# Turned probabilities written directly from a second score product in an attention stage of a four-stage fp32 kernel

## What was changed

The third stage is written anew and without loops. For each group the 128x1024 score product is still made and reduced, but only its maximum for each query is kept. The maxima, split in two parts and negated, are turned to rows and stand as two more rows under the turned queries, against two rows of ones under the turned keys. A second product then gives, for 128 keys and 512 queries, the transposed logits with the maximum taken off; ScalarE takes their exponential, with the mask as a bias for each key, and writes the turned probabilities, which go into the values product as they are. The sums for the softmax come from GpSimd, which adds two tiles of 128 keys and then two such pairs, and from a product of each such sum with ones. Keys and queries are turned unsplit, split on ScalarE and VectorE, and laid under one another by DMA from SBUF to SBUF. Cut to the added lines (the lines taken out are in the listing above):

```diff
+    SPLIT = 3 * DH
+    DEEP = SPLIT + 2
...
+    RING = 4
+    PAIRS, QUADS = MT // 2, MT // 4
+    UNITS = [
+        [("S", 1, 0), ("S", 1, 1), ("S", 1, 2)],
+        [("K", 2, 0), ("S", 1, 3), ("S", 1, 4)],
+        [("Q", 2, 0), ("S", 1, 5), ("S", 1, 6)],
+        [("S", 1, 7), ("S", 1, 8), ("S", 1, 9)],
+        [("S", 1, 10), ("S", 1, 11)],
+        [("M", 1, 0), ("S", 1, 12), ("S", 1, 13)],
+        [("T", -1, 0), ("S", 1, 14), ("S", 1, 15)],
+        [("M", 1, 1)],
+    ]
+    FIRST = -2
+    TOTALS = {7: 0, 12: 1}
...
+    def tile(G, kt):
+        return G * MT + kt
+    def logit_slot(G, kt, e):
+        n = tile(G, kt) * GH + e
         return n % 2, n // 2
+    def exps(G, kt):
+        return logit_slot(G, kt, GH - 1)[1] + 1
...
+        kh, kl = sb("kh", [P, M], F32R), sb("kl", [P, M], F32R)
+        qh, ql = sb("qh", [P, S], F32R), sb("ql", [P, S], F32R)
+        kT = [sb(f"kT{i}", [P, GH, M], F32R) for i in range(3)]
+        qT = [sb(f"qT{i}", [P, GH, S], F32R) for i in range(3)]
+        plain = [sb(f"plain{i}", [P, M]) for i in range(2)]
+        top = [sb(f"top{i}", [P, GH, QT]) for i in range(2)]
+        ml = [sb(f"ml{i}", [P, QT, P], F32R) for i in range(2)]
+        pT = [sb(f"pT{i}", [P, GH, S]) for i in range(RING)]
+        ps = [sb(f"ps{i}", [P, GH, S]) for i in range(2)]
+        quad = sb("quad", [P, GH, S])
+        pvs, sms, o = sb("pvs", [P, S]), sb("sms", [P, S]), sb("o", [P, QT, GD])
+        rden = sb("rden", [P, QT, GH])
...
+        st = [es.enter_context(nc.psum_tensor(f"c_st{i}", [P, S], F32)) for i in range(2)]
+        pv = es.enter_context(nc.psum_tensor("c_pv", [P, S], F32))
+        sm = es.enter_context(nc.psum_tensor("c_sm", [P, S], F32))
...
+            def pack_keys(X):
+                i, n = place["K", X, 0]
+                sp.wait_ge(kh_done, X + 1)
+                for e in range(GH):
+                    own = slice(e * DH, (e + 1) * DH)
+                    for part in range(2):
+                        sp.dma_start(kT[X % 3][part * DH:(part + 1) * DH, e, :].bitcast(F32), kh[own, :].bitcast(F32)
+                                     ).then_inc(k_packed[X % 3], 16)
+                sp.wait_ge(slot_free[i], n + 1)
+                for e in range(GH):
+                    sp.dma_start(kT[X % 3][2 * DH:3 * DH, e, :].bitcast(F32),
+                                 kl[e * DH:(e + 1) * DH, :].bitcast(F32)).then_inc(k_packed[X % 3], 16)
...
+            for G in range(FIRST, N + 1):
+                if 0 <= G + 1 < N:
+                    load_v(G + 1)
+                if G % 2 and 0 <= (G + 3) // 2 < batches:
+                    load_mask((G + 3) // 2)
+                if G + 2 < N:
+                    pack_keys(G + 2)
+                if G + 4 < N:
+                    load_k(G + 4)
+                if G + 2 < N:
+                    pack_queries(G + 2)
+                if G % 2 == 0 and 2 <= (G + 4) // 2 < batches:
+                    load_x((G + 4) // 2)
+                if G >= 1:
+                    store(G - 1)
+                if 1 <= G + 1 < N:
+                    load_out(G + 1)
...
+            def add_pair(G, j):
+                c = tile(G, 2 * j + 1)
+                pool.wait_ge(st_free[1], exps(G, 2 * j + 1))
+                wait(pool, quad_done, (G * PAIRS + j) // 2)
+                nc.gpsimd.tensor_tensor(ps[j % 2][:, :, :], pT[(c - 1) % RING][:, :, :], pT[c % RING][:, :, :], ALU.add
+                                        ).then_inc(ps_done, 1)
+            def add_quad(G, j):
+                pool.wait_ge(ps_done, G * PAIRS + 2 * j + 2)
+                wait(pool, sums_done, G * QUADS + j)
+                nc.gpsimd.tensor_tensor(quad[:, :, :], ps[0][:, :, :], ps[1][:, :, :], ALU.add).then_inc(quad_done, 1)
...
+            for G in range(N):
+                for j in range(PAIRS):
+                    add_pair(G, j)
+                    if j % 2:
+                        add_quad(G, j // 2)
+                if G % 2 and (G + 3) // 2 < batches:
+                    root((G + 3) // 2)
...
+            def turn_keys(X):
+                pe.wait_ge(k_loaded[X % 2], (X // 2) * 16 + 16)
+                out, full = acquire(("K", X, 0))
                 for m in range(MT):
+                    mm = nc.tensor.transpose(out[:, m * P:(m + 1) * P], k_in[X % 2][:, m, :], ident[:, :])
+                mm.then_inc(full, 1)
...
+            def scores(X, s):
+                if s == 0:
+                    pe.wait_ge(k_packed[X % 3], (X // 3 + 1) * (3 * GH * 16))
+                    pe.wait_ge(q_packed[X % 3], (X // 3 + 1) * (3 * GH * 16))
+                out, full = acquire(("S", X, s))
+                e, t = s // QT, s % QT
+                for n in range(2):
+                    mm = nc.tensor.matmul(out[:, n * 512:(n + 1) * 512], qT[X % 3][0:SPLIT, e, t * P:(t + 1) * P],
+                                          kT[X % 3][0:SPLIT, e, n * 512:(n + 1) * 512], start=True, stop=True)
+                mm.then_inc(full, 1)
+            def turn_maxima(X, i):
+                pe.wait_ge(m_ready, X * 2 + i + 1)
+                out, full = acquire(("M", X, i))
+                for t in range(QT):
+                    mm = nc.tensor.transpose(out[:, t * P:(t + 1) * P].bitcast(F32R), ml[i][:, t, :], identr[:, :])
+                mm.then_inc(full, 1)
+            def turn_back(X):
+                pe.wait_ge(copied, X * 2 + 2)
+                out, full = acquire(("T", X, 0))
+                for part, src in enumerate((pvs, sms)):
                     for t in range(QT):
+                        mm = nc.tensor.transpose(out[:, part * S + t * P:part * S + (t + 1) * P],
+                                                 src[:, t * P:(t + 1) * P], ident[:, :])
+                mm.then_inc(full, 1)
...
+            def logits(G, kt, e):
+                i, n = logit_slot(G, kt, e)
+                if kt == 0 and e % 2 == 0:
+                    pe.wait_ge(m_rows, G * 2 + e // 2 + 1)
+                elif kt == 0:
+                    j, turned = place["M", G, e // 2]
+                    pe.wait_ge(slot_free[j], turned + 1)
+                wait(pe, st_free[i], n)
+                nc.tensor.matmul(st[i][:, :], kT[G % 3][0:DEEP, e, kt * P:(kt + 1) * P], qT[G % 3][0:DEEP, e, :],
+                                 start=True, stop=True).then_inc(st_full[i], 1)
+            def weighted_values(G, kt):
+                pe.wait_ge(st_free[1], exps(G, kt))
+                if kt == 0:
+                    pe.wait_ge(v_loaded[G % 2], (G // 2) * 16 + 16)
+                    wait(pe, copied, G * 2 - 1)
                 for e in range(GH):
+                    mm = nc.tensor.matmul(pv[e * DH:(e + 1) * DH, :], v[G % 2][:, kt, e * DH:(e + 1) * DH],
+                                          pT[tile(G, kt) % RING][:, e, :], start=(kt == 0), stop=(kt == MT - 1))
+                mm.then_inc(pv_step, 1)
+            def totals(G, j):
+                pe.wait_ge(quad_done, G * QUADS + j + 1)
+                if j == 0:
+                    wait(pe, copied, G * 2)
+                for e in range(GH):
+                    mm = nc.tensor.matmul(sm[e * DH:(e + 1) * DH, :], ones[:, :], quad[:, e, :],
+                                          start=(j == 0), stop=(j == QUADS - 1))
+                mm.then_inc(sums_done, 1)
...
+            for G in range(FIRST, N + 1):
+                for kt in range(MT):
+                    todo = units(G, kt)
+                    if 0 <= G < N:
+                        logits(G, kt, 0)
+                        logits(G, kt, 1)
+                    if todo:
+                        shared(todo[0])
+                    if 0 <= G < N:
+                        logits(G, kt, 2)
+                        logits(G, kt, 3)
+                    if kt and 0 <= G < N:
+                        weighted_values(G, kt - 1)
+                    if not kt and 0 <= G - 1:
+                        weighted_values(G - 1, MT - 1)
+                    if totals_at(G, kt):
+                        totals(*totals_at(G, kt))
+                    for unit in todo[1:]:
+                        shared(unit)
...
+            def keys_high(X):
+                src = filled(("K", X, 0))
+                if X:
+                    act.wait_ge(k_packed[(X - 1) % 3], ((X - 1) // 3 + 1) * (3 * GH * 16))
+                nc.scalar.copy(kh[:, :], src[:, :]).then_inc(kh_done, 1)
...
+            def maxima_rows(X, i):
+                src = filled(("M", X, i))
+                nc.scalar.copy(qT[X % 3][SPLIT:DEEP, 2 * i, :], src[0:2, 0:S]).then_inc(m_rows, 1)
+                act.wait_ge(m_rows, X * 2 + i + 1)
+                j, _ = place["M", X, i]
+                nc.scalar.copy(qT[X % 3][SPLIT:DEEP, 2 * i + 1, :], src[64:66, 0:S]).then_inc(slot_free[j], 1)
+            def exponent(G, kt, e):
+                i, n = logit_slot(G, kt, e)
+                c = tile(G, kt)
+                if e == 0:
+                    if kt == 0:
```

(251 more changed lines are left out.)

243 lines of the change are left out of this document (86 added, 157 removed).

## What the kernel has to compute

```python
x = x + attn16(layernorm(x), ctx)          # stage 1
x = x + ternary_ffn(layernorm(x))          # stage 2
Q = split_heads(layernorm(x)) * 32 ** -0.5 # stage 3
K, V = split_heads(ctx[..., :256]), split_heads(ctx[..., 256:])
logits = einsum("bhqd,bhkd->bhqk", Q, K) + b[0] - 1e30 * (1 - mask)
x = x + einsum("bhqk,bhkd->bhqd", softmax(logits), V)
x = x + gelu_ffn(layernorm(x))             # stage 4
```

## Baseline

| what | value |
|---|---|
| measured runs | 4023.27, 4024.56, 4026.35 us |
| profiled execution: span, first to last instruction | 4025.9 us, 1.3 us above the median of the runs (no time of its own is listed beside the span) |
| TensorE, busy | 3578.4 us (89%) |
| VectorE, busy | 2690.7 us (67%) |
| ScalarE, busy | 1979.8 us (49%) |
| GpSimd, busy | 1130.4 us (28%) |
| mean granted clock of TensorE | 0.954 |
| DMA | 136.79 MB, mean 34 GB/s |

### Profiler output for the unedited kernel

How to read it: one execution, slowest core, us unless ns; L and a number is a source line. 1 busy time by engine, 2 the same in 40 slices (tenths; PEclk the granted TensorE clock), 3 DMA queues, 4 the chain that set the end, 5 groups by cost and what they waited for, 6 DMA issues and landing times. The chain is left out here.

```text
span 4025.9 us, 69761 instructions
## 1 busy us (share of the span) xinstructions
PE 3578.4 (89%) x24306; PEld 2733.1 (68%) x24306; DVE 2690.7 (67%) x5148; ACT 1979.8 (49%) x3242; POOL 1130.4 (28%) x976
## 2 busy tenths in 40 slices
PE   7999999999999999999999999997454999999788
PEld 6777777777777777777777777775233666666577
DVE  5765767566566666657666666664786888888644
ACT  3444445344444434434444444443344888878422
POOL 3322322323233232323323323321012232232122
PEclk8999999999999999999999999999697999999899
DMA  2000001001000100100110010000112111111111
GB/s 77 23 29 29 18 29 35 14 23 39 29 15 29 35 23 14 43 25 14 38 34 15 14 43 24 14 24 22 62 47 84 33 53 42 57 52 37 44 42 32
DMA packets 173395, 136.79 MB, mean 34 GB/s; under 512 B 7136, under 2 KB 163168, under 8 KB 173152
## 3 DMA queue, kind: packets, MB, share of 16 engines
q1 hardware_dynamic: 173152, 133.62, 10.7%
HBM read 116.82 MB, written 16.78 MB: 33 GB/s over the span
## 5 line engine op out<-in xcount | busy, mean ns | idle before, releaser
L719 DVE CUSTOM_DVE_ANT_0 a_scored<-a_slot,a_zero 128x1024 f32<-128x1024 f32 x512 | 626.6, 1224 | 668.1 <-PE a_slot L489 652.3
L640 ACT ACTIVATE a_probs<-a_scored,a_bias 128x1024 f32<-128x1024 f32 x512 | 591.1, 1154 | 487.6 <-DVE a_bias L723 487.0
L500 PE MATMUL a_tb<-a_ident,a_probs 128*128 128x128 f32 x4096 | 559.9, 279 | 88.9 <-DVE a_pt L729 76.8
L500 PEld LDWEIGHTS a_tb<-a_ident,a_probs 128*128 128x128 f32 x4096 | 488.9, 144 | 182.0 <-DVE a_pt L729 88.1
L516 PE MATMUL a_pv<-a_pt,a_v 128*64 128x256 f32 x4096 | 531.1, 397 | 2.7 <-issue 2.7
L343 POOL TENSOR_SCALAR a_kst<-a_k_raw 128x1024 fp32r<-128x1024 f32 x128 | 132.2, 1051 | 1240.8 <-ACT a_k_raw L622 1240.8
L646 ACT COPY a_pt<-a_tb 128x512 f32<-128x512 f32 x512 | 298.8, 584 | 221.4 <-PE a_tb L500 219.7
L516 PEld LDWEIGHTS a_pv<-a_pt,a_v 128*64 128x64 f32 x4096 | 274.4, 139 | 162.5 <-issue 66.6
L729 DVE COPY a_pt<-a_tb 128x512 f32<-128x512 f32 x512 | 348.8, 681 | 40.3 <-PE a_tb L500 40.3
L1751 DVE CUSTOM_DVE_ANT_0 c_masked<-c_slot,c_penalty 128x1024 f32<-128x1024 f32 x256 | 312.6, 1221 | 32.1 <-PE c_slot L1590 28.0
L1669 ACT ACTIVATE c_probs<-c_masked,c_shift 128x1024 f32<-128x1024 f32 x256 | 295.1, 1153 | 46.0 <-DVE c_shift L1751 45.2
(11 more groups left out here) (222 smaller groups left out, 7261.5 us busy)
## 6 DMA issues: line engine op xcount, KB each, us to landing
a_ctx_in<-in_ctx SPq DMA_DIRECT2D x32, 512.0 KB, 4.8
a_wk_raw<-in_L_xattn_Wkv SPq DMA_DIRECT2D x64, 256.0 KB, 2.7
a_wv_raw<-in_L_xattn_Wkv SPq DMA_DIRECT2D x32, 512.0 KB, 3.7
a_wq_raw<-in_L_xattn_Wq SPq DMA_DIRECT2D x64, 128.0 KB, 2.4
c_k_in<-in_ctx SPq DMA_DIRECT2D x16, 512.0 KB, 4.3
c_v<-in_ctx SPq DMA_DIRECT2D x16, 512.0 KB, 3.9
a_xn<-in_x SPq DMA_DIRECT2D x8, 512.0 KB, 4.3
a_xo<-in_x SPq DMA_DIRECT2D x8, 512.0 KB, 4.1
```

The lines of the kernel that those rows point to most:

```text
L500: mm = nc.tensor.transpose(tb[k][:, j * P:(j + 1) * P], p[s % 2][:, m:m + P], ident[:, :])
L640: nc.scalar.activation(p[s % 2][:, :], scored[s % 2][:, :], ACT.Exp, bias=bias[:, s:s + 1], scale=SCALE, accum_out=dsum[:, s:s + 1]).then_ ...
L719: nc.vector.tensor_tensor_reduce(scored[s % 2][:, :], src[:, :], zero[:, 0:1].to_broadcast([P, M]), 1.0, LEAST, ALU.add, ALU.max, rowmax[: ...
```

## Forecast, written ahead of the run

The third stage was taken as bound by TensorE and the order of its work; 15 groups of 35 us plus 75 us make 600 us against 690, 90 less, 80 kept: 3945 us, range 3885 to 4010.

## On the chip

New time over old: 1.0199, so slower.

The kernel with the change takes 4102.74 us (median of 4 runs, 4101.4 to 4111.68); the kernel before took 4025.45 us on the same chip (4 runs). The ratio is 1.0199, 95% interval 1.0184 to 1.0213: slower by 77 us.

A forecast was written before the change was run, and what follows sets the result against it.

The forecast's parts named there:

- forecast of 600 us: Third stage: 15 groups of 35 us plus 75 us make 600 us, against 690 before.
- filling and draining: Third stage's start (first group's scores run alone) and end (pair, quad, ones, turn back): about 75 us beside 15 groups.
- What the change removes: Third stage: eight transposes a step leave TensorE, about 13 us a group, with the ScalarE and VectorE copies emptying them.
- TensorE's work at 31 us a group: Third stage: TensorE's sum falls from 41.7 to about 31 us a group after transposes leave and second products come.
- GpSimd's additions: Third stage, GpSimd: six additions of 2048 columns a group at 4.6 us each, 28 us.
- 35 us a group: Third stage: four engines' sums of 31, 28, 26 and 28 us are near one another; with waits, 35 us a group.
- that of the logits for exponentials: Third stage: logits have two buffers, so two of a tile's four products wait for exponentials; no separate size given.
- The way to slower that was named: Third stage: product, exponential, addition, reduction wait in turn; tile 5.3 us, group 42.4, stage 711, kernel 4045; slower 0.10.

## Review

### Why the prediction was wrong

The forecast was 3945 us, 80 us faster; measured were 4102.74 us, 77 us slower (ratio 1.0199). The main cause: two small results that a group hands on at its end stood in queues behind long work, and while they were awaited TensorE, whose work the change had cut, stood idle. One is the power -1/2 of the next batch's variance, a 1.0 us operation on GpSimd behind additions of 4.5 us each; VectorE waited up to 13.5 us for it, six times. The other is the last maxima of a group, for which TensorE waited up to 2.9 us in nearly every group: VectorE makes them by two reductions of 1.22 us, and these come behind the scaling of the last result. With the power moved ahead of two additions the kernel took 4036.6 us, with the last score product and split of maxima earlier 4061.0, with both 4005.0 against 4024.7 before: the same work in another order changes the sign. That is 96 us of the 170 by which the stage missed its forecast of 600 us; the other 74 are in a group that was sized too short and in filling and draining.

- **What the change removes: right; the sum after it came out too low.** Eight transposes a step and the two copies behind them left. The forecast put TensorE's work at 31 us a group afterwards, which its own terms do not give. Before, TensorE was 92% busy in groups of 41.7 us, 38 us; 13 less for the transposes and 8.5 and 2 more for the second products and the products with ones make 36; 24 fewer turns, at the 0.1 us that each of the eight transposes was put at, leave 33 to 34. Measured were 34.2 us in a short group, and 33.1 at a granted clock of 1.00 with both waits gone. The new steady tile (logits, score products, values product) took 4.32 us, eight of them 34.6 us.
- **GpSimd's additions: right in size, wrong in effect.** They were put at 4.6 us each, 28 us a group, and took 4.57, 27.4. The Trainium skill, page "GPSIMD Engine Reference", section "3.1 Elementwise — side-by-side cycle accounting", gives 4497 ns for an addition of 2048 fp32 columns; this trace, with 4574, agrees. That the additions fit into the group said nothing of what is queued behind them. With the sums left out altogether the kernel took 4006.7 us: the stage was 39 us shorter than with the power moved, 28 of it in 15 groups, about what two products with ones of 1.0 us each take, and 9.5 by the last quad at the end. The tiles in the middle of a group kept 4.3 us.
- **The step that failed: 35 us a group.** The sums of TensorE, VectorE, ScalarE and GpSimd (31, 28, 26, 28 us) were compared, and a few microseconds added for waits between them, of which only that of the logits for exponentials was named; in the whole stage that one was 9.8 us. Measured: 658.1 us for 15 groups (3151.72 to 3809.78), 43.9 each, 8.9 more than forecast, 133 us in all. Which operation stands behind which in each queue, at the group's end, was not read from the diff, though it shows it: the power is the last line of GpSimd's loop, and VectorE asks for it in the group's last tile, ahead of the next maxima.
  - 56.5 us of it is the power's place (stage 770.4 us, 713.9 with it moved): six long groups fell from 48.8 us on average to 39.5, and the short ones stayed at 41. Of these 9.3 us, 7.2 is TensorE's stop in the group shown. In the stop its granted clock fell to 0.50, which is 1.2 GHz, and stayed there while work went on; a pair of products took 1.22 us where it had taken 0.73, and by 3518 us the clock was back at 1.00. The Trainium skill, page "TensorE: Matmul & The Clock Gate", section "What's actually happening", describes an array that goes to half clock when idle and comes back with activity; the trace agrees. Between 3506 and 3515 us TensorE was busy 4.17 us at 0.50; at 1.00 this work would have taken about 2 us less (an estimate from the two clocks), which is what is left of the 9.3. No run shows the clock's part by itself.
  - 34.0 us is the maxima's chain (736.4 us with it moved alone), 39.3 once the power is out of the way (713.9 to 674.6).
  - With both moved a group takes 37.4 us on average (3148.11 to 3709.78 for 15), still 2.4 over the forecast, 37 us in all. In a group of 36.9 us the two tiles that also turn keys or queries take 4.7 and 4.9 us, the one that turns the first maxima and has a product with ones 5.8, and the other five 4.2 to 4.3. TensorE idles 3.7 us in it, about the 4 us that were added for waits, so what is left is about the 2 to 3 us by which the sum was too low.
- **Filling and draining: too small.** 75 us were put beside the 15 groups; 112 were measured. The first exponential comes 69.9 us into the stage (3081.80 to 3151.72) where it came after 32.5 (3082.76 to 3115.29). Ahead of it stand 24 packing transfers, the last of which TensorE waits for until 3118, and then all scores of the first group, until 3148, at a granted clock of 0.50. The last group takes 26.1 us, and 16.3 follow until the next stage's first load. So the miss is 133 + 37 = 170 us on the forecast stage of 600. No run changed the filling; with both moves its 69.8 us are still there.
- **The way to slower that was named had the direction right, for another reason.** It had a tile of 5.3 us throughout, by a ring of product, exponential, addition and reduction, and 4045 us, 58 short of the measured time. The tile held at 4.3 us in the group's middle; the time went at its end.

### What to carry to other kernels

When a rewrite brings several engines to similar loads, their sums give only a floor: go through each engine's queue in program order, and for every small result that another engine waits for, add up what stands ahead of it and what stands behind the wait. Give a long-running helper engine no small operation that others need, or put it ahead of the long ones; here one moved line was worth 56 us of stage time and a second move 39. Add up the terms of a sum again before it is used; here some 2 us a group were lost in it, over 30 us in the stage. And a pipeline that runs a group ahead pays for that group at its start: count the fill by the first useful exponential.

### What the runs showed of the hardware

A VectorE operation can wait inside its own duration while GpSimd adds. The split of the maxima's high part, 128x8, took 0.17 us or up to 1.66; with GpSimd's additions left out it never took more than 0.18. The drawn-out ones end with the addition that began before them, here at 3530.18 and 3530.15 us (with the change as it was):

```profile
3525.56 4.59 POOL L1520 TENSOR_TENSOR c_ps<-c_pT 128x2048 f32<-128x2048 f32 x1 [4.06 <-ACT c_pT L1702]
3528.55 1.63 DVE L1813 TENSOR_SCALAR c_ml<-c_top 128x8 fp32r<-128x8 f32 x1
```

VectorE's addition of 128x512 from two SBUF tensors took 0.69 us without GpSimd's additions and up to 4.07 with them. The reductions, with one input in PSUM, kept their 1.22 us in both. Duration in ns, min/median/max, with the change as it was (first) and with the sums left out (second):

```profile
L1813 DVE TENSOR_SCALAR c_ml<-c_top x32: 169/176/1655, 3137.0 to 3801.2; 128x8 fp32r<-128x8 f32 x32
...
L1831 DVE TENSOR_TENSOR c_x_out<-c_x_out,c_o x16: 691/1848/4069, 3221.4 to 3848.7; 128x512 f32<-128x512 f32 x16
```

```profile
L1803 DVE TENSOR_SCALAR c_ml<-c_top x32: 169/173/176, 3126.8 to 3707.7; 128x8 fp32r<-128x8 f32 x32
...
L1821 DVE TENSOR_TENSOR c_x_out<-c_x_out,c_o x16: 691/691/694, 3207.9 to 3743.2; 128x512 f32<-128x512 f32 x16
```

The Trainium skill, page "SBUF — State Buffer", section "Who interferes with whom", says that VectorE contends with GpSimd's reads when both its inputs lie in SBUF or when it runs in a two-port mode, and that whichever starts first holds the shared ports for its whole instruction while the other is blocked. These rows agree with it, by the ends of the pair above; whether the 128x8 split runs in a two-port mode no run shows. The split that ends a group was not drawn out (0.17 or 0.18 us in all 16 with the change as it was), so this is no part of the waits at the group's end.
